# Moving the per-pair wavelet gates from VectorE to GpSimd, and the scaling and merging behind them by one slot, in a one-core vision kernel

## The diff under test

The gates of the pairs after the first are computed by POOL, by seven tensor_tensor operations with drains between them (the divisor by a power of -1, and the product with the level scale first), one slot later than before. The scaling by ACT and the merges by POOL move by one slot too, except the odd half of the last merge, which now shares its slot with the even half; the store keeps its slot. Two waits are new: ACT's exponential waits for the gates of the pair before, and the logits on DVE wait for the exponential of the pair before.

```diff
-            dots_3=-20, sums=-18, logits=-18, expo=-17, gates=-17, scale_deep=-16, scale_1_0=-15, scale_1_1=-14,
-            scale_1_2=-13, merge_3=-15, merge_2=-14, merge_lo=-13, merge_hi=-12, merge_even=-11, merge_odd=-10, h_store=-9)
+            dots_3=-20, sums=-18, logits=-18, expo=-17, gates=-16, scale_deep=-15, scale_1_0=-14, scale_1_1=-13,
+            scale_1_2=-12, merge_3=-14, merge_2=-13, merge_lo=-12, merge_hi=-11, merge_even=-10, merge_odd=-10, h_store=-9)
...
+EARLY_SPLITS, EARLY_MERGES, EARLY_GATES = 1, 1, 1
...
+        minus_one = sb("minus_one", [P, 2])
...
+                nc.gpsimd.memset(minus_one[:], -1.0)
...
+                def gates():
+                    TT = nc.gpsimd.tensor_tensor
+                    e3 = expo[:, 0:9].rearrange("p (l o) -> p l o", l=3)
+                    scaled = gate[:, 0:9].rearrange("p (l o) -> p l o", l=3)
+                    TT(gate_den[:, 0:3], e3[:, :, 0], e3[:, :, 1], ALU.add)
+                    TT(gate_den[:, 3:4], expo[:, 9:10], minus_one[:, 0:1], ALU.subtract)
+                    pool.drain()
+                    TT(gate_den[:, 0:3], gate_den[:, 0:3], e3[:, :, 2], ALU.add)
+                    TT(gate[:, 0:9], expo[:, 0:9], gate_scale[:, 0:9], ALU.mult)
+                    pool.drain()
+                    TT(gate_den[:], gate_den[:], minus_one[:, 0:1].to_broadcast([P, 4]), ALU.pow)
+                    pool.drain()
+                    TT(scaled, scaled, gate_den[:, 0:3].unsqueeze(2).to_broadcast([P, 3, 3]), ALU.mult)
+                    TT(gate[:, 9:10], gate_den[:, 3:4], gate_scale[:, 9:10], ALU.mult)
+                    pool.drain().then_inc(S["gated"], 1)
...
+                    if (k := pair_at(slot, "gates")) is not None and k >= EARLY_GATES:   # POOL, before its wavelet pieces
+                        pool.wait_ge(S["expo_done"], k + 1)
+                        pool.wait_ge(S["merged"], k)
+                        gates()
...
+                        if k:
+                            act.wait_ge(S["gated"], k)                                   # ACT, before the exponential
...
+                        if k:
+                            dve.wait_ge(S["expo_done"], k)                               # DVE, before the logits
...
-                    if (k := pair_at(slot, "gates")) is not None:
+                    if (k := pair_at(slot, "gates")) is not None and k < EARLY_GATES:    # DVE
```

More of the change, by code:

```diff
@@ L71 @@
 CONST_SLOT = -11
-EARLY_SPLITS, EARLY_MERGES = 1, 1
+EARLY_SPLITS, EARLY_MERGES, EARLY_GATES = 1, 1, 1
 GENERAL = ((0, "down", 0), (0, "tr2", 1), (1, "qt", 0), (2, "kt", 1), (3, "up0", 0), (4, "up1", 1), (5, "up2", 0),
```

## The program it belongs to

```python
# x: 16 images of 256 x 256
cur, details = img, []
for _ in range(3):                       # three Haar analysis levels
    cur, h, v, d = _dwt2(cur); details.append((h, v, d))
aw = sigmoid(cur.reshape(B, -1) @ Wa + ba)
rec = cur * aw[:, :, None]
for (h, v, d), (Wd, bd) in zip(reversed(details), det_params):
    w = softmax(stack([h, v, d], 1).reshape(B, -1) @ Wd + bd, axis=-1)   # three gates of a level
    rec = _idwt2(rec, h * w[:, 0], v * w[:, 1], d * w[:, 2])             # scaled bands, merged
h = rec
h = h + attention(layernorm(h))          # 16 heads, banded over chunks of 64 tokens
h = h + ffn(layernorm(h))                # 256 -> 1024 -> 256, fp8 / fp16 rounding
```

## Baseline

| | before |
|---|---|
| median of 3 runs | 478.27 us (478.08 to 482.79) |
| the profiled execution's own time | 480.71 us |
| its span | 478.8 us |
| mean granted PE clock | 0.937 of full speed |
| busy: PE, DVE, ACT, POOL | 389.5, 331.0, 263.5, 214.8 us |
| chain that ended last: PE, DVE, issue, DVE queue | 69%, 20%, 4%, 4% |

### Profiler output for the unedited kernel

The page is one execution under the profiler, slowest core; times in us unless marked ns, Lnnn a source line. Parts: engine busy times, 40 slices in busy tenths (PEclk is TensorE's granted clock), DMA queues, the critical chain, the costliest instruction groups (busy, mean ns, idle before and its releaser), DMA issues.

```text
span 478.8 us, 12222 instructions
## 1 busy us (share of the span) xinstructions
PE 389.5 (81%) x4533; PEld 250.6 (52%) x4533; DVE 331.0 (69%) x857; ACT 263.5 (55%) x500; POOL 214.8 (45%) x388
## 2 busy tenths in 40 slices
PE   0001834798878999899989999999999998988976
PEld 0001522344434666566656666667676765655664
DVE  6898578577787778887887788776767656452251
ACT  1010430324753678377747774777666666667733
POOL 9864592473486248734872551164203020220220
PEclk9999975567977999999999999999999999899998
DMA  8541391255162426343635153425242332000001
GB/s 336 214 143 33 110 279 51 77 167 178 34 191 74 128 76 186 99 119 103 188 97 154 55 150 100 143 61 166 78 145 62 118 90 89 25 21 4 23 25 45
DMA packets 52158, 53.13 MB, mean 111 GB/s; under 512 B 4466, under 2 KB 46066, under 8 KB 51826
## 3 DMA queue, kind: packets, MB, share of 16 engines
q1 hardware_dynamic: 52098, 52.34, 35.9%
HBM read 31.20 MB, written 22.17 MB: 111 GB/s over the span
## 4 chain that ended last, share of the span: by engine, by line
PE 69%; DVE 20%; issue 4%; DVEq 4%; ACT 1%; DMA 1%; ACTq 0%
PE ps_g L923 33%; PE ps_h L951 9%; PE ps_a L934 6%; PE ps_b L942 6%; PE ps_g L1087 6%; PE ps_t L959 4%; DVE tops L781 4%; PE ps_g L920 3%; DVE dot_junk L853 3%; PE ps_g L1049 2%; DVE n L840 2%; DVE vals L751 1%; DVE dot_junk L862 1%; DVE w_sb L840 1%; DMA xb<-x 1%
## 5 line engine op out<-in xcount | busy, mean ns | idle before, releaser
L781 DVE TENSOR_REDUCE tops<-ps_a 128x10 f32<-128x640 f32 x128 | 105.2, 822 | 64.6 <-PE ps_a L934 62.8
L617 ACT ACTIVATE probs<-ps_b,exp_scale 128x768 f32<-128x768 f32 x128 | 115.1, 899 | 15.0 <-PE ps_b L942 14.7
L923 PE MATMUL ps_g<-wqkv_sb,w 128*128 128x256 f16 x768 | 95.1, 275 | 1.7 <-DVE wqkv_sb L768 1.7
L606 ACT ACTIVATE wqkv_sb<-ps_g,small_sb,w_scales 128x256 fp8e4<-128x256 f32 x128 | 65.2, 559 | 37.5 <-PE ps_g L923 37.1
L923 PEld LDWEIGHTS ps_g<-wqkv_sb,w 128*128 128x128 f16 x768 | 71.9, 99 | 20.8 <-issue 10.9
L557 POOL TENSOR_TENSOR w_raw<-w_raw,h 128x512 f32<-128x512 f32 x16 | 20.3, 1267 | 104.7 <-DVE w_raw L816 104.6
L923 PE MATMUL ps_g<-n1t,wqkv 128*128 128x256 f16 x384 | 58.9, 295 | 0.0
L934 PE MATMUL ps_a<-stack_k,stack_q 48*64 48x128 f16 (+1 forms) x1024 | 45.4, 256 | 14.8 <-DVE tops L781 14.7
L951 PE MATMUL ps_h<-probs,vals 128*32 128x192 f32 x1024 | 56.9, 341 | 0.3 <-DVE logit L874 0.2
L942 PE MATMUL ps_b<-stack_q,stack_k 53*128 53x192 f16 x512 | 44.3, 252 | 1.7 <-ACT probs L617 1.7
L934 PEld LDWEIGHTS ps_a<-stack_k,stack_q 48*64 48x64 f16 x1024 | 19.4, 109 | 43.6 <-issue 23.2
(11 more groups left out here) (143 smaller groups left out, 619.2 us busy)
## 6 DMA issues: line engine op xcount, KB each, us to landing
stack_q<-qk_dram SPq DMA_DIRECT2D x16, 512.0 KB, 3.8
stack_k<-qk_dram SPq DMA_DIRECT2D x16, 512.0 KB, 4.8
qk_dram<-parts_q SPq DMA_DIRECT2D x48, 128.0 KB, 1.9
qk_dram<-parts_k SPq DMA_DIRECT2D x48, 128.0 KB, 2.0
xb<-x SPq DMA_DIRECT2D x8, 512.0 KB, 3.7
h_dram<-merged SPq DMA_DIRECT2D x32, 128.0 KB, 2.8
h<-h_dram SPq DMA_DIRECT2D x32, 128.0 KB, 3.2
out<-w_sb SPq DMA_DIRECT2D x16, 128.0 KB, 1.9
```

The lines of the kernel that those rows point to most:

```text
L606: last = nc.scalar.activation(hid_q[:, f, :], general(f"up{n}")[:, (f % 2) * TOK:(f % 2 + 1) * TOK], ACT.Relu, bias=b1[:, f:f + 1], scale= ...
L617: nc.scalar.activation(probs[:, j % 4], ps_b[:, :, 0:2 * SPAN], ACT.Exp, scale=exp_scale[:, 0:1]).then_inc(S["exp_done"], 1)
L781: V.tensor_reduce(tops[:, i % 2, j::DUOS, 1:6], ps_a[:, :, 0:5 * W].rearrange("p g (c t) -> p g c t", c=5), AX_X, ALU.max).then_inc(S["max ...
L923: last = mm(dst, weights(a, k), tokens(b, k), start=(bias is None and n == 0 and k == 0), stop=(n == len(HI_LO) - 1 and k == 1))
```

## Timing with the edit

Run time went up by 1.8%.

| | before | after |
|---|---|---|
| median | 478.17 us (475.98 to 482.79, 4 runs) | 486.25 us (483.81 to 487.83, 4 runs) |
| ratio after/before, 95% interval | | 1.0179 [1.0127, 1.0231] |
| profiled execution: own time, span | 480.71, 478.8 us | 484.97, 483.2 us |
| mean granted PE clock | 0.937 | 0.940 |
| busy: PE, DVE, ACT, POOL | 389.5, 331.0, 263.5, 214.8 us | 391.3, 329.0, 263.6, 231.2 us |

What follows compares the result with a forecast made beforehand. PE was taken to bound the kernel from the fourth pair on, so gates there give about nothing; in the fill 3.8 us leave the path, of which 2 us count, giving 476.3 us, range 473.8 to 479.6.

Steps and rivals of the forecast that it cites:

- From the fourth pair on, TensorE is the bound where the gates are: Steady pairs, 200 to 250 us: PE busy 48.58 of 50 us, so moving gates off DVE gives about nothing.
- 3.8 us of gates leave the path while the pipeline fills: Pipeline fill: DVE's gates leave the chain of waits, 3.8 us in sum, of which 2 us were counted on.
- the three passages: Chain of waits through DVE's gates during the fill: 1.15 us from 46.69, an estimated 1.0 near 84.14, 1.67 from 123.76.
- The gates take GpSimd about 2.5 us in an idle stretch: Seven small POOL operations with drains, some 2.5 us, within 8.58 us idle, ready before ACT scales one slot later.
- The merges end about 1.4 us later: POOL's merges, moved one slot: end estimated about 1.4 us later, still ahead of what loads them.
- VectorE's normalisations go on colliding with GpSimd's merges as before: DVE's normalisations against POOL's merges: collisions continue as before, merely with other merges; no cost was given.
- The strongest way to slower: Scaling delays ACT's exponential and PE, 0.5 us or more in seven pairs; merges hit normalisations harder; 482 us.

## Afterwards

### Why the prediction was wrong

Forecast were 476.3 us and a range of 473.8 to 479.6; measured were 486.25 us, a ratio of 1.0179 [1.0127, 1.0231].

**The main cause** is a collision of GpSimd (POOL) with VectorE (DVE), not the moved gates. The change moves merge_lo, a merge of GpSimd, one slot on. There it falls behind GpSimd's wait of 1.4 us for a ScalarE result, and so the two last merges of each pair of images start 1.37 us behind VectorE's maxima of their slot instead of 0.04. VectorE's 128x768 dot product then waits for the second of these merges and takes 2.03 us instead of 0.95, in four steady pairs, in a slot where TensorE waits for VectorE. The traces show four steps of 1.18, 1.13, 1.14 and 1.14 us, together 4.6 us, and 1.4 us behind the first: with small differences the other way, 5.9 us between 139.5 and 333 us. Moving merge_lo back alone gave 478.45 us, ratio to before 0.9995 [0.9952, 1.0039]; moving merge_lo and merge_hi one slot on in the kernel before, and nothing else, gave 485.86 us, ratio 1.0125 [1.0072, 1.0178].

Point by point:

- *From the fourth pair on, TensorE is the bound where the gates are, so they give nothing.* Right. The four slots around the gates of such a pair (46 to 50) took 11.89 us before and 11.88 after.
- *3.8 us of gates leave the path while the pipeline fills, of which 2 us count.* Wrong for the first of the three passages, and the gain didn't last. The gates of the first of these pairs stayed on the chain, on GpSimd, and take 2.6 us there instead of 1.15; the other two passages left it. In the profile the changed kernel was 2.5 to 3.3 us ahead while the pipeline filled, then lost 2.4 us of it between slots 30 and 34, where TensorE's granted clock was 0.56 against 1.00 before. With the gates on GpSimd and every slot as before, the kernel took 477.23 us, ratio 0.9976 [0.9935, 1.0017]: a gain of 1.1 us by the ratio, 3.1 at most, and none isn't excluded. The size agrees with the forecast, but isn't resolved, as runs of the kernel before lie between 474 and 485 us.
- *The gates take GpSimd about 2.5 us in an idle stretch, and are ready in time.* Right in the steady pairs: 2.6 us, 218.02 to 220.64, with ScalarE scaling from 225.29. In the fill ScalarE stood idle for them twice, 2.48 and 4.61 us. It did so for 7.1 us in all in the kernel with merge_lo moved back too, whose time is that of before, so this wasn't the loss.
- *The merges end about 1.4 us later, still ahead of what loads them.* Right in size, 1.33 us by the start of the last ones against VectorE's maxima, and in the steady pairs no engine waits for a load of images. While the pipeline fills the loads weren't ahead: VectorE waited 0.49 and 2.38 us for two of them, where before it had waited 2.25 us for one, and the chain now runs through both. The later store wasn't the cost: with the last merges cut into short pieces they end later still, and the time was 480.03 us.
- *VectorE's normalisations go on colliding with GpSimd's merges as before, merely with other ones.* This is the step that failed: the forecast put the cost of these collisions at nothing. The two normalisations did stay the same, 1.99 and 2.04 us. But the sum left out the instruction behind them, and it cost 1.1 us in each of four pairs: before, the dot product began 0.08 us after the last merge had ended and in front of the next GpSimd instruction, and it lost that gap. Shifting GpSimd by about the length of one merge (1.28 us) made three collisions out of two. The row that told so stood in the trace of before: the dot at 237.13 us, the merges' end at 237.05.
- *The strongest way to slower, 482 us: ScalarE delayed by the scaling in its new slot, and later merges hitting the normalisations harder.* The first half didn't occur: with the scaling in its new slot and merge_lo back, the time is that of before. The second half names the right pair of engines but the wrong instruction, and was sized too small.

The Trainium skill, page "SBUF — State Buffer", section "Who interferes with whom", says that VectorE and GpSimd share a pair of SBUF ports under an exclusive lock; that an instruction of VectorE with two SBUF inputs contends with one of GpSimd that reads SBUF; and that, against a 2-port mode of VectorE, whoever issues first has the pair for the whole instruction and the other is fully blocked. The traces agree: the dot product (two SBUF inputs) rose from 0.95 to 2.03 us, the pair of normalisations took 0.73 us in GpSimd's gaps and 2.04 us beside its merges, while the maxima, read from PSUM, kept 0.79 to 0.83 us everywhere. With GpSimd's last merges cut from two of 128x512 into eight of 128x128, which took the time back to a ratio of 1.0010 [0.9972, 1.0048] to before, the dot's wait fell from 1.08 to 0.27 us, and GpSimd's merges were stretched from 2.56 to 4.95 us.

What stays open: the medians differ by 8.1 us, the two profiled spans by 4.4. Between 139.5 and 333 us the profiles differ by 5.9 us; later the kernel before lost 1.5 us, with a granted clock of 0.91 from 400 to 420 us where the changed one had 1.00. Against the kernel with merge_lo alone put back the profiles differ by 8.45 us (484.97 and 476.52), 3.0 of them before slot 38 and 5.4 behind it. Of the part before, 1.8 us come between slots 30 and 34, at a granted clock of 0.56 against 0.82, a low clock that the four profiles with merge_lo late in pairs 1 and 2 and the last merges whole show (0.55 or 0.56). That merge_lo brings it about isn't shown: with it late in these pairs alone, the ratio to before was 1.0017 [0.9981, 1.0054]. Why runs of one kernel differ by several microseconds wasn't tried. A candidate is what a collision does to the clock. Behind the first step TensorE had idled 2.54 us instead of 1.60, and the busy table of the 15 us behind it (granted clock after POOL's column) has 0.88 before and 0.75 after:

```profile
145.00:160.00 15.00, 13.40 (x149) 7.54 (x146) 10.60 (x27) 7.22 (x12) 7.49 (x14) 0.88 0.22 61
```

```profile
145.00:160.00 15.00, 12.46 (x122) 6.83 (x120) 9.63 (x23) 5.77 (x9) 7.95 (x13) 0.75 0.30 78
```

That fits the 1.4 us, and the 1.6 us behind the second step in the kernel where only merge_lo and merge_hi were late and in the one with all slots moved and the gates on VectorE (granted clock 0.91 in the 20 us around it in both), but how often it happens in unprofiled runs isn't shown.

### What to carry to other kernels

When a change moves work on GpSimd, lay its new order beside VectorE's and look for SBUF-to-SBUF instructions of VectorE that used to fall into a gap of GpSimd, most of all in slots where TensorE waits for VectorE; each one that loses its gap pays up to a whole GpSimd instruction. A slot number isn't a time: moving a piece past a wait in its engine's own order delays all that follows by the piece's length. If a collision can't be scheduled away, cut the long instruction of the engine that is off the path into pieces.

### What the runs showed of the hardware that wasn't expected

- Between back-to-back instructions of the two engines the turn changed hands: two normalisations and a dot on VectorE met three GpSimd instructions in a row and each waited for one, so that a pair of normalisations of 0.73 us lasted 2.04, and a dot of 0.95 lasted 2.03.
- Eight merges of 128x128 took 4.95 us beside VectorE's work and two of 128x512 took 2.56 us, yet the kernel with the eight ran at 1.0010 of the time before, and the one with the two at 1.0179: the engine that is off the path should be the one that waits.
- A power on GpSimd is dear for its size: 0.70 us for 128x2 and 1.01 us for 128x4, where a sum or product of 128x1 to 128x9 mostly took 0.20 us.
